# Key mask preset in the scores' PSUM banks by ScalarE, in a two-layer cross-attention kernel

## What was changed

The mask row becomes a tile `neg` of all 128 partitions, stored to DRAM at the start and loaded once per batch. ScalarE copies it, repeated over 16 head slots, into the two PSUM banks of the scores, once for each score, after DVE has shifted the score before. All score matmuls of the second layer then add to what stands in PSUM (`start=False`). In the second layer's period PE's order changes: `queries(2)` and `queries(3)` go ahead of `score(1)` and `score(2)`, and `then(3)` goes ahead of `score(3)`.

```diff
@@ build_keys
-        neg_row = sb("kv_neg_row", [1, BS])
+        neg_all = sb("kv_neg_all", [P, BS])
-            dve.tensor_scalar(neg_row[:], keep[0:1, :], -NEG, NEG, ALU.mult, ALU.add).then_inc(neg_made, 1)
+            dve.tensor_scalar(neg_all[:], keep[:], -NEG, NEG, ALU.mult, ALU.add).then_inc(neg_made, 1)
@@ build_layers, SP
+            def load_neg(b):
+                sp.dma_start(neg[:], scratch["neg"].rearrange("p (b s) -> b p s", s=S)[b]).then_inc(neg_loaded, 16)
...
                     load_v(*following)
+                    load_neg(following[1])
@@ ACT
+            def preset(n, half):
+                act.wait_ge(shifted, n)
+                act.wait_ge(neg_loaded, 16 * (half - 7))
+                act.activation(scores[:].rearrange("p b (h s) -> p (b h) s", s=S),
+                               neg[:].unsqueeze(1).to_broadcast([P, HEADS, S]), ACT.Copy).then_inc(neg_preset, 1)
+
+            def preset_next(second, a, c):
+                if not second or a is None or (a.fixed and a.n == 2 * NT - 1 and c == 3):
+                    return
+                preset(4 * a.n + c + 1, a.half + 1 if c == 3 and a.u else a.half)
...
+                preset_next(second, a, 0)
                 exps(a, 0)
                 queries(second, a, 2)
+                preset_next(second, a, 1)
                 exps(a, 1)
                 high_probs(a, 0)
+                preset_next(second, a, 2)
                 exps(a, 2)
                 queries(second, a, 3)
...
                 x2_high(m, 3)
+                preset_next(second, a, 3)
@@ PE, score
+                if second:
+                    pe.wait_ge(neg_preset, n - 4 * NT + 1)
-                    start = b % 2 == 0
-                    if second and start:
-
-                        pe.matmul(scores[:, b:b + 2].rearrange("p b (h s) -> p (b h) s", s=S), ones_r[:],
-                                  neg_r[:].unsqueeze(1).to_broadcast([P, 2 * HC, S]), start=True, stop=False,
-                                  skip_group_check=True)
-                        start = False
+                    start = b % 2 == 0 and not second
@@ PE, body (the first layer keeps the order before)
+                if second:
+                    queries(second, a, 2)
+                    score(second, a, 1)
+                    then(second, m, 1)
+                    turn(second, a, 0)
+                    queries(second, a, 3)
+                    score(second, a, 2)
+                    then(second, m, 2)
+                    turn(second, a, 1)
+                    then(second, m, 3)
+                    score(second, a, 3)
```

More of the change, by code:

```diff
@@ L116, in _ @@
             sp.wait_ge(neg_made, 1)
-            sp.dma_start(scratch["neg"], neg_row[:]).then_inc(neg_stored, 16)
+            sp.dma_start(scratch["neg"], neg_all[:]).then_inc(neg_stored, 16)
             for g in range(GROUPS):
@@ L289, in build_layers @@
     x_sum = at("x_sum", [P, 2, N], F32, shared)
+    neg = at("neg", [P, S], F32, shared + 4 * KB)
     base = shared + 8 * KB
@@ L310, in build_layers @@
     ident, tri = persist["ident"], persist["tri"]
-    ones_r, neg_r, ones = persist["ones_r"], persist["neg_r"], persist["ones"]
+    ones = persist["ones"]
     row_max, row_sum, row_inv = persist["row_max"], persist["row_sum"], persist["row_inv"]
@@ L351, in build_layers @@
         probs_ready, t_ready = sem("probs_ready"), sem("t_ready")
+        neg_preset, neg_loaded = sem("neg_preset"), sem("neg_loaded")
         pT_hi_made, pT_lo_made = sem("pT_hi_made"), sem("pT_lo_made")
@@ L374, in load_k @@
                                      src[h * HD:(h + 1) * HD, part]).then_inc(k_loaded, 16)
-                if layer:
-                    row = scratch["neg"].rearrange("a (b s) -> b a s", s=S)[b]
-                    sp.dma_start(neg_r[0:1, :].bitcast(F32), row).then_inc(k_loaded, 16)
+            def load_neg(b):
+                sp.dma_start(neg[:], scratch["neg"].rearrange("p (b s) -> b p s", s=S)[b]).then_inc(neg_loaded, 16)
             def load_v(layer, b):
@@ L431, in body @@
                     if a is None:
+                        sp.wait_ge(x_lo_made, 4 * NT)
+                        load_neg(0)
                         sp.wait_ge(f_ready, 8 * NT)
@@ L473, in _ @@
             pool.memset(half[:], 0.5)
-            pool.memset(ones_r[:].bitcast(F32), 1.0)
-            pool.memset(neg_r[:].bitcast(F32), 0.0)
             pool.memset(k_hl[:].bitcast(F32), 0.0)
@@ L689, in body @@
                 if a is None and not second:
+                    preset(4 * NT, NT // 2)
                     act.wait_ge(w1_loaded, 16 * 2 * JH)
                     split_high(w1[1][0], w1_raw[1], 2, w1_hi_made)
+                preset_next(second, a, 0)
                 exps(a, 0)
                 queries(second, a, 2)
+                preset_next(second, a, 1)
                 exps(a, 1)
                 high_probs(a, 0)
+                preset_next(second, a, 2)
                 exps(a, 2)
@@ L1057, in score @@
                 if c == 0 and a.u == 0:
[L1058 to L1061, removed]
+                    pe.wait_ge(k_loaded, 128 * a.half + 128)
+                if second:
+                    pe.wait_ge(neg_preset, n - 4 * NT + 1)
                 for b in range(QB):
                     q = slice(b * P, (b + 1) * P)
-                    start = b % 2 == 0
-                    if second and start:
-                        pe.matmul(scores[:, b:b + 2].rearrange("p b (h s) -> p (b h) s", s=S), ones_r[:],
-                                  neg_r[:].unsqueeze(1).to_broadcast([P, 2 * HC, S]), start=True, stop=False,
-                                  skip_group_check=True)
-                        start = False
+                    start = b % 2 == 0 and not second
                     pe.matmul(scores[:, b], q_hi[:, c % 2, q], k_hl[:, 0, c], start=start, stop=False,
@@ L1148, in body @@
                 then(second, m, 0)
[L1149 to L1158, removed]
+                if second:
[9 more added lines that the diff above has]
+                    score(second, a, 3)
+                else:
+                    score(second, a, 1)
+                    queries(second, a, 2)
+                    then(second, m, 1)
+                    turn(second, a, 0)
+                    score(second, a, 2)
+                    queries(second, a, 3)
+                    then(second, m, 2)
+                    turn(second, a, 1)
+                    score(second, a, 3)
+                    then(second, m, 3)
                 first(second, m, 4)
@@ L1197, in build @@
         persist = {"bias": sb("bias", [P, 6 * C + J]), "ident": sb("ident", [P, P]), "tri": sb("tri", [P, 2, S]),
-                   "ones_r": sb("ones_r", [P, P], F32R), "neg_r": sb("neg_r", [P, S], F32R), "ones": sb("ones", [P, 2]),
+                   "ones": sb("ones", [P, 2]),
                    "row_max": sb("row_max", [P, 2, HEADS]), "row_sum": sb("row_sum", [P, 2, HEADS]),
@@ L1217, in build @@
             "v": nc.dram_tensor("v_scratch", [2, 2, BS, DIM], F32, kind="Internal").ap(),
-            "neg": nc.dram_tensor("neg_scratch", [1, BS], F32, kind="Internal").ap(),
+            "neg": nc.dram_tensor("neg_scratch", [P, BS], F32, kind="Internal").ap(),
             "x1_hi": nc.dram_tensor("x1_hi_scratch", [DIM, B * TOK], F32, kind="Internal").ap(),
```

## What the kernel has to compute

```python
# x: (8, 1024, 512), ctx: (8, 64, 512), 16 heads of 32, all float32
# layer 0: x = x + softmax(q k^T / sqrt(32)) v Wo + bo;  x = x + gelu(x W1 + b1) W2 + b2
# layer 1 (queries = x, keys = values = ctx):
Q = relu(queries @ Wq.T + bq); K = relu(keys @ Wk.T + bk); V = relu(values @ Wv.T + bv)
scores = einsum('bqd,bkd->bqk', Q_, K_) / sqrt(d)             # per head
key_mask = sign(abs(sum(keys, axis=-1)))                       # tiled over the heads
scores = where(key_mask == 0.0, NEG, scores)                   # NEG = -2**32 + 1
scores = where(tril == 0.0, NEG, scores)                       # causal
attn = softmax(scores) * query_mask
out = layer_norm(merge_heads(attn @ V_) + queries)
```

## Where the time went without the edit

| | |
|---|---|
| median of 3 runs | 2667.23 us (2665.87 to 2667.54) |
| profiled execution | 2668.61 us, span 2666.5 us |
| PE busy | 2544.8 us, 95% |
| DVE, ACT, POOL busy | 1384.0 (52%), 1066.9 (40%), 859.8 (32%) us |
| PE busy in 1800 to 2200, 2200 to 2600 us (second layer) | 393.08, 389.58 of 400 us |
| granted TensorE clock, both stretches | 1.00 |
| PE busy in 2600 to 2666 us (last tile, no MLP left beside it) | 34.75 of 66 us |

### Profiler output for the unedited kernel

How to read it: one execution, slowest core, us unless ns; L and a number is a source line. 1 busy time by engine, 2 the same in 40 slices (tenths; PEclk the granted TensorE clock), 3 DMA queues, 4 the chain that set the end, 5 groups by cost and what they waited for, 6 DMA issues and landing times.

```text
span 2666.5 us, 33930 instructions
## 1 busy us (share of the span) xinstructions
PE 2544.8 (95%) x12488; PEld 2130.9 (80%) x12488; DVE 1384.0 (52%) x1956; ACT 1066.9 (40%) x1551; POOL 859.8 (32%) x593
## 2 busy tenths in 40 slices
PE   7499999999999999999999999999999999999995
PEld 5378888888888888888888888888888888888874
DVE  6544455544455444555432555555565555555564
ACT  1243334333334333334333444444444444444433
POOL 0332221222211222212202245434444445444445
PEclk9799999999999999999999999999999999999997
DMA  6522202222102222022233111121212112121200
GB/s 210 155 68 83 70 18 79 84 83 80 53 35 86 81 80 87 23 65 79 68 131 118 34 57 45 49 70 63 71 63 71 47 35 67 47 71 63 71 16 32
DMA packets 149706, 187.32 MB, mean 70 GB/s; under 512 B 56929, under 2 KB 65377, under 8 KB 149602
## 3 DMA queue, kind: packets, MB, share of 16 engines
q1 hardware_dynamic: 149602, 185.78, 21.7%
HBM read 110.25 MB, written 75.50 MB: 70 GB/s over the span
## 4 chain that ended last, share of the span: by engine, by line
PE 81%; DVE 5%; issue 4%; POOL 3%; ACT 3%; POOLq 0%; DVEq 0%; ACTq 0%
PE mlp L987 26%; PE mlp L1009 20%; PE acc L1034 11%; PE acc L1122 7%; PE acc L1106 6%; PE turned L1089 3%; DVE probs L797 2%; PE scores L1071 2%; DVE row_max L795 2%; PE scores L1075 2%; PE scores L1073 2%; POOL q_lo L496 1%; PE scores L1067 1%; PE acc L1135 1%; POOL probs L487 1%
## 5 line engine op out<-in xcount | busy, mean ns | idle before, releaser
L759 DVE TENSOR_TENSOR g_lo<-g_full,g_hi 128x512 fp32r<-128x512 f32 x256 | 209.5, 818 | 572.2 <-ACT g_hi L651 572.2
L487 POOL TENSOR_TENSOR probs<-probs,row_inv 128x1024 f32<-128x1024 f32 x128 | 244.1, 1907 | 663.2 <-DVE row_inv L818 560.1
L645 ACT ACTIVATE g_full<-mlp,bias 128x512 f32<-128x512 f32 x256 | 176.3, 689 | 427.0 <-PE mlp L987 426.9
L611 ACT ACTIVATE probs<-probs 128x1024 f32<-128x1024 f32 x128 | 135.5, 1058 | 340.4 <-DVE probs L797 340.4
L773 DVE TENSOR_TENSOR x_res<-mlp,x_res 128x512 f32<-128x512 f32 x192 | 132.3, 689 | 255.1 <-PE mlp L1009 254.6
L1034 PE MATMUL acc<-xo_hi,wq_hi 128*128 128x512 f32 x512 | 201.2, 393 | 26.7 <-POOL xo_lo L482 23.8
L492 POOL TENSOR_TENSOR h_lo<-x_res,h_hi 128x512 fp32r<-128x512 f32 x64 | 82.5, 1289 | 414.2 <-ACT h_hi L637 414.2
L500 POOL TENSOR_TENSOR xo_lo<-x_res,xo_hi 128x512 fp32r<-128x512 f32 x64 | 82.7, 1292 | 389.0 <-ACT xo_hi L659 389.0
L987 PE MATMUL mlp<-h_hi,w1a_hi 128*128 128x512 f32 x512 | 202.1, 395 | 2.9 <-POOL h_lo L492 2.9
L987 PE MATMUL mlp<-h_hi,w1b_hi 128*128 128x512 f32 x512 | 203.5, 398 | 0.0
L1009 PE MATMUL mlp<-g_hi,w2b_hi 128*128 128x512 f32 x512 | 202.4, 395 | 0.3
(11 more groups left out here) (134 smaller groups left out, 5920.4 us busy)
## 6 DMA issues: line engine op xcount, KB each, us to landing
x_in<-in_xT SPq DMA_DIRECT2D x16, 1024.0 KB, 7.0
x_res<-in_xT SPq DMA_DIRECT2D x16, 1024.0 KB, 12.5
x_hi_scratch<-h_hi SPq DMA_DIRECT2D x16, 1024.0 KB, 9.1
x_lo_scratch<-h_lo SPq DMA_DIRECT2D x16, 1024.0 KB, 11.4
y_scratch<-x_res SPq DMA_DIRECT2D x16, 1024.0 KB, 4.7
h_hi<-x_hi_scratch SPq DMA_DIRECT2D x16, 1024.0 KB, 5.9
h_lo<-x_lo_scratch SPq DMA_DIRECT2D x16, 1024.0 KB, 8.5
x_res<-y_scratch SPq DMA_DIRECT2D x16, 1024.0 KB, 5.5
```

The source lines that it names most:

```text
L487: pool.tensor_tensor(p3, p3, row_inv[:, c % 2].unsqueeze(2).to_broadcast([P, HEADS, S]), ALU.mult).then_inc(probs_ready, 1)
L611: act.activation(probs[:, c % 2], probs[:, c % 2], ACT.Exp, scale=SCALE).then_inc(exp_made, 1)
L645: act.activation(g_full[:, j % 2], mlp[:, j % 2], ACT.Gelu_apprx_tanh, bias=b1[:, JH * second + j:JH * second + j + 1]).then_inc(gelu_made, 1)
L759: dve.tensor_tensor(g_lo[:, j % 4], g_full[:, j % 2], g_hi[:, j % 4], ALU.subtract).then_inc(g_lo_made, 1)
```

## Timing with the edit

Change in run time: +0.98%.

The changed kernel takes 2694.07 us (2692.65 to 2697.18) against 2667.39 us before: ratio 1.0098, 95% interval 1.0082 to 1.0114. It is slower by 1%, above the stated range.

A forecast was written before the change was run, and what follows sets the result against it. PE was taken to bound the second layer, held once a tile by a chain through the other engines. Net losses of about 11 us over fifteen tiles and some 2 us in the last gave 2678 us, range 2658 to 2690.

The forecast's parts named there:

- the sum for the chain: First shift to the fourth score's `q_lo`: three presets of 1.06 us plus the exposed 1.28 us table load, 4.5 us longer.
- what PE gives back: At the chain's end: two masks of the fourth score (0.46 us) and the third output block (2.76 us), 3.2 us.
- +0.2 us for a second tile: Net loss in each of seven second tiles, where about 1.0 us of the chain's growth comes back.
- the term for a first tile: Net loss of 1.2 us in each of eight first tiles, where causal steps already hide what second tiles get back.
- all 27.6 us of waits: PE's waits in the second layer, all placed at the fourth score's first matmul, for `q_lo` or the shift.
- 2 at the end: Some 2 us lost in the last tile, where PE has nothing to fill with.
- falling into waits: The masks of scores 1 to 3, taken off PE, were said to fall into waits and so counted as no gain.

## Afterwards

### Why it is slower, and why the prediction missed the size

**The cause.** The mask matmuls gave place to copies on ScalarE (presets) that stand in the one serial chain of a tile: shift (DVE takes the row maximum off a score), exponential, row sums, next shift, three times over, up to the low part of the fourth group's queries, for which the fourth score waits. In ScalarE's order each preset stands ahead of the exponential and adds 1.03 us to that chain, and the first one uncovers a table load of 1.28 us that had been hidden in a wait. With nothing changed but the presets' place (behind the exponentials), the kernel took 2639.41 us, ratio 0.9884 to the kernel before, where the change as made has 1.0098: the same copies, 2.1% of the time apart. With only the table loaded early, it took 2666.80 us (0.9983), so somewhat over half of the distance is the load's, with what it did to the clock.

**Right: the sum for the chain.** The prediction had the chain longer by 4.5 us in a batch's first tile and 3.5 us in its second one. From the first shift's start to the end of that low part it measures 25.74 us after (2092.72 to 2118.46) and 21.42 before, +4.3; in the second tile 22.83 against 19.53, +3.3. On ScalarE the preset, the table load and the exponential follow each other without a gap, as forecast. The Trainium skill's page "ScalarE: Activation LUTs", section "Step-by-step: what each stage is for", says that the compiler puts the load right before the function that needs it; the trace agrees (preset 2020.35, load 2021.40, exponential 2022.69 us).

**Right: what PE gives back.** Two masks and the third output block, 3.2 us, were set against the chain, which leaves +0.2 us for a second tile; it measures +0.13 (74.74 to 74.87 us). The presets with PE's order of before took 2750.56 us, 3.0% above the kernel before. In its second tiles the fourth score starts 25.23 us behind the first, exactly as in the changed kernel, and the period is 79.2 to 80.4 us instead of 74.9: 2.75 us are the block, which now follows that score instead of running ahead of it, and 1.2 us or more the clock, at which the score takes 2.73 instead of 1.54 us. The order was worth 0.5% without the presets (2657.57 us, 0.9949), and about 2% with them.

**Wrong: the term for a first tile, +1.2 us (4.5 us of chain less the 3.2 us given back).** It measures +2.7 us, and +3.7 in two tiles. Missing was the clock, which the prediction put at nothing without a reason. PE now waits 3.17 us before the fourth score (1.18 us in the kernel before), and behind the wait the granted clock is 0.52 on average, so nearly all the time at the lower of its two levels, 1.2 and 2.4 GHz; the twelve matmuls of the score take 2.67 us and the block after them 3.12, where they take 1.54 and 2.75 us at clock 1.00 in the run with the filler that follows. The prediction added up waits and durations at full clock and never asked how long PE would stand idle in one piece. It could have: its own numbers put the chain's growth of over 4 us into one place. Nine matmuls into a bank that nobody reads, issued in that idle time, kept the clock at 1.00 and brought the kernel from 1.0098 to 1.0046 times the time before, and the sum of the periods of seven first tiles down by 10.3 us. The Trainium skill's page "TensorE: Matmul & The Clock Gate", section "What's actually happening", says that the half rate is the idle state and that activity releases it; the stretches agree (0.52, then 0.86, then 1.00 as PE works on).

**A line read wrongly, without effect on the sum.** The prediction took all 27.6 us of waits for waits ahead of the fourth score. 11.9 us of them, those for DVE's shift, stand ahead of the second score: in the first tile at 2080 us of the kernel before, PE waits 1.09 us before the second score and 1.18 us before the fourth.

**Smaller misses.** With the clock kept up by the filler, a first tile is still 1.5 us above the kernel before, not 1.2: the output block that moved ahead of the fourth score no longer covers DVE's work behind it, and a block of the next half starts about 0.25 us late, when DVE has added the output before it to `x_res` (2121.05 to 2121.73); the six matmuls ahead of the block span 1.61 us, 2120.17 to 2121.78, against 1.36. The last two tiles together lost 6.2 us (4.1 in the period before the last and 2.1 in the last), where some 3 were forecast. Part of it is the clock again. In the period before the last PE waits 2.88 us for `xo_lo`, before and after the change alike; the 24 matmuls behind that wait take 5.57 us before (2596.79 to 2602.36, granted clock 1.00) and 7.19 us after (2618.87 to 2626.06, clock 0.76 from 2620 to 2627 us), so 1.6 of the 4.1 us. With the filler they take 8.40 us, so there it gained nothing: that period is 75.63 us long with it and 75.68 us without. The rest stays open. The start of the kernel was 2.0 us earlier in the profiled execution, which other runs of the study do not all repeat.

**The account.** Of the 25.8 us between the two profiled spans, 10.3 are the clock in seven first tiles (their periods with and without the filler), 10.5 what is left there, nearly all of it the longer chain, 0.8 the second tiles, 6.2 the last two tiles, less 2.0 at the start. The prediction's terms add up to 13 us (0.2 in seven tiles, 1.2 in eight, 2 at the end), 2680 us, where it stated 2678. For the chain they were nearly right, 1.5 us a first tile against 1.2; the clock came on top with about as much again.

**The gain that was left out as "falling into waits".** Taking 128 matmuls at 0.23 us off PE is worth something once the chain does not hide it: against the kernel with the new order and the masks (2657.57 us), the one with the presets behind the exponentials (2639.41 us) is 18 us faster, of 29 us of mask matmuls. In second tiles it is 74.2 to 72.4 us, the whole 1.8 us that a tile's masks take.

### What to carry to other kernels

When work moves from the busiest engine to an idle one, ask where in the idle engine's order it lands: ahead of a link of the serial chain it costs its full length, behind that link it may be free. An instruction put between a wait and an activation that needs a table load also makes that load visible, where the wait had hidden it. When a chain grows, look at the longest single piece of PE's idle time, not only at the sum, since behind a piece of 2.5 to 3.3 us the clock was often down here. And a new order of PE and a new producer for PSUM should be timed apart: here the order alone gained 0.5% and the presets alone lost 3%.

### What the runs showed of the hardware

- The clock often falls behind one piece of idle time of 2.5 to 3.3 us, but not always. With the table loaded early, a wait of 2.98 us (first tile at 1655 us) was followed by 0.50, one of 3.15 us (at 2111 us) by 1.00. With the presets in PE's old order, waits before a second score of 2.47 us (at 1481 us) and 2.70 us (at 1805 us) were followed by 0.53 and 0.57, another of 2.70 us (at 1643 us) by 1.00. Waits of 1.87 us and less were never followed by a lower clock in the second layer ahead of its last two tiles.
- How long it stays low differs too. In one first tile of the changed kernel the clock was still 0.50 from 1811.9 to 1814.0 us, 2.8 us behind the wait and later, and that tile took 80.3 instead of 79.3 us.
- ScalarE copied 128x1024 elements, the mask tile repeated 16 times, into two PSUM banks in 1.03 us, as fast as its exponential of the same size from SBUF to SBUF (1.06 us).
- The exponential started 0.01 us behind the end of the table load.
